# Adjacency blocks 1, 3, 5 and 7 issued on ScalarE's DMA queue, the other loads on SyncE's

## The diff under test

The loop on SyncE's queue keeps blocks 2, 4 and 6 (block 0 is issued ahead of it). ScalarE issues blocks 1, 3, 5 and 7 as the first instructions of its program. The semaphores and the instructions that wait for them stay as they were.

```diff
@@ sync
             sp.dma_start(wcat[0][:, :, :], w0).then_inc(w0_landed, 16)
-            for r in range(1, M):
+            for r in range(2, M, 2):
                 load_block(r)
             sp.dma_start(wcat[1][:, :, :], w1).then_inc(w1_landed, 16)
@@ scalar
+            for r in range(1, M, 2):
+                act.dma_start(A32[:, r, :, :].rearrange("p k i -> p (k i)"), adj_t[r]).then_inc(adj_landed[r], 16)
             act.wait_ge(consts, 7)
             nc.scalar.activation(first_root[:, :], seed[:, :], ACT.Sqrt)
             act.wait_ge(ident_made, 2)
             nc.scalar.activation(ident_bf[:, :], ident[:, :], ACT.Copy).then_inc(ident_made, 1)
```

## The computation

```python
def reference(x, adj, Ws, bias, weight_1):       # x (8, 1024, 128), adj (1024, 1024), float32
    h = relu(layernorm(x))
    L = -(dinv[:, None] * A * dinv[None, :])     # A: adj without its diagonal, dinv = A.sum(1) ** -0.5
    T1 = L @ h
    T2 = 2 * L @ T1 - h
    x = x + h @ Ws[0] + T1 @ Ws[1] + T2 @ Ws[2] + bias
    h = relu(layernorm(x))
    parts = [h, adj @ h, adj @ (adj @ h), adj @ (adj @ (adj @ h))]
    return x + sum(parts[i] @ W[i] for i in range(4))   # W: slices of weight_1, those of equal powers added
```

## Where the time went without the edit

| what | before |
|---|---|
| time, median of 3 runs | 97.45 us (97.15 to 97.6) |
| the profiled execution's own time | 96.89 us |
| its span on the slowest core | 94.9 us (all cores: 93.7 to 94.9) |
| granted TensorE clock | 1.000 (core 5: 0.999) |
| busy: PE, DVE, ACT, POOL | 86.0, 59.1, 39.8, 17.9 us |
| chain that ended last | PE 55%, DVE 19%, ACT 10%, DMA 8%, issue 3%, POOL 2% |
| adjacency loads, issue to landing | 8 of 512 KB, median 10.7 us |

### Its profile

One profiled execution on the slowest core, in us unless ns is written; L12 is line 12 of the kernel. 1 busy time (PEld: TensorE's weight loads), 2 busy tenths in 40 slices (PEclk: granted clock), 3 DMA queues, 4 the chain that ended last, 5 costly groups with the idle time before them and its releaser, 6 DMA issues.

```text
span 94.9 us, 3078 instructions; the slowest of 8 cores (93.7 to 94.9 us)
## 1 busy us (share of the span) xinstructions
PE 86.0 (91%) x1270; PEld 73.9 (78%) x1270; DVE 59.1 (62%) x226; ACT 39.8 (42%) x82; POOL 17.9 (19%) x39
## 2 busy tenths in 40 slices
PE   0997979997997999999997999999999999999990
PEld 0333457886864999889996948958999999999990
DVE  2180789999877994788997776412497085604211
ACT  6000598786635930055302278569275053300000
POOL 2000315223440299200002008113100000000000
PEclk9999999999999999999999999999999999999999
DMA  1979999950000000000000000000000000000421
GB/s 44 258 218 298 311 324 326 342 176 5 7 0 0 0 7 0 0 7 0 3 7 3 0 0 7 0 0 0 7 0 0 7 0 0 7 0 0 112 67 48
DMA packets 3037, 6.15 MB, mean 65 GB/s; under 512 B 336, under 2 KB 1616, under 8 KB 3024
## 3 DMA queue, kind: packets, MB, share of 16 engines
q1 hardware_dynamic: 3024, 5.97, 20.6%
HBM read 5.44 MB, written 0.52 MB: 63 GB/s over the span
## 4 chain that ended last, share of the span: by engine, by line
PE 55%; DVE 19%; ACT 10%; DMA 8%; issue 3%; POOL 2%; SPq 1%; ACTq 0%; DVEq 0%; POOLq 0%
DMA A<-in_adj_dram 8%; PE psW L505 6%; PE psW L502 6%; PE psW L503 6%; ACT ATh L289 6%; DVE ATl L728 4%; PE psT L502 4%; PE psT L505 3%; PE psT L503 3%; DVE ATl L737 3%; PE psY L502 3%; PE psY L505 3%; PE psY L503 3%; ACT Zh L307 3%; POOL AZl L225 2%
## 5 line engine op out<-in xcount | busy, mean ns | idle before, releaser
L502 PE MATMUL psW<-Zh,ATh 128*128 128x128 f16 x132 | 23.8, 219 | 0.0
L505 PE MATMUL psW<-Zl,ATh 128*128 128x128 f16 x132 | 23.8, 219 | 0.0
L503 PE MATMUL psW<-Zh,ATl 128*128 128x128 f16 x132 | 23.8, 219 | 0.0
L505 PEld LDWEIGHTS psW<-Zl,ATh 128*128 128x128 f16 x132 | 12.9, 98 | 0.1
L503 PEld LDWEIGHTS psW<-Zh,ATl 128*128 128x128 f16 x132 | 12.9, 98 | 0.0
L502 PEld LDWEIGHTS psW<-Zh,ATh 128*128 128x128 f16 x132 | 12.9, 98 | 0.0
L502 PE MATMUL psT<-Zh,ATh 128*128 128x128 f16 x72 | 12.5, 219 | 0.0
L503 PE MATMUL psT<-Zh,ATl 128*128 128x128 f16 x72 | 12.5, 219 | 0.0
L505 PE MATMUL psT<-Zl,ATh 128*128 128x128 f16 x72 | 12.5, 219 | 0.0
L289 ACT ACTIVATE ATh<-A,scale 128x1024 f16<-128x1024 f32 x8 | 9.2, 1149 | 6.7 <-DVE scale L709 6.6
L502 PE MATMUL psY<-Zh,ATh 128*128 128x128 f16 x60 | 11.4, 219 | 0.0
(11 more groups left out here) (193 smaller groups left out, 208.3 us busy)
## 6 DMA issues: line engine op xcount, KB each, us to landing
A<-in_adj_dram SPq DMA_DIRECT2D x8, 512.0 KB, 10.7
x_in<-in_x_dram SPq DMA_DIRECT2D x2, 256.0 KB, 3.6
out_dram<-result SPq DMA_DIRECT2D x8, 64.0 KB, 1.8
w_in<-in_L_gnn_weight_dram SPq DMA_DIRECT2D x1, 448.0 KB, 14.6
w_in<-in_L_gnn_Ws_dram SPq DMA_DIRECT2D x1, 192.0 KB, 7.2
bias_b<-in_L_gnn_bias_dram SPq DMA_DIRECT2D x1, 64.0 KB, 14.3
```

Source lines behind the costliest of these rows:

```text
L502: nc.tensor.matmul(y_tile(p, t), h, z[:, k, :], start=first, stop=False)
L503: nc.tensor.matmul(y_tile(p, t), l, z[:, k, :], start=False, stop=False)
L505: last = nc.tensor.matmul(y_tile(p, t), h, zl[:, k, :], start=False, stop=(k == M - 1 and (p != 2 or t % 2 == 1)))
```

## On the chip

The edit cost 5.6% of the run time.

The kernel takes 103.65 us (median of 4 runs, 102.07 to 104.02) against 97.38 us for the kernel before, measured beside it: slower, with a ratio of 1.0556 (95% interval 1.0453 to 1.0658). Every core lost: the spans in the profiled execution (103.88 us) are 98.4 to 101.9 us, where they were 93.7 to 94.9.

What follows compares the result with a forecast made beforehand. Block 0's load was taken to bound the start, everything behind following in order. Its 1.1 to 2.7 us delay and TensorE's 1.0 us overlap, taken together as 1.7 us: 99.1 us, from 98.0 to 100.6.

Steps and rivals of the forecast that it cites:

- an even share: DMA queues: x and block 0 (1.05 MB) get equal bytes beside them; block 0 lands 1.1 to 2.7 us later.
- The prediction's upper figure, 2.6 MB: Bytes moved by block 0's landing if as much else runs ahead as before; at 304 GB/s, block 0 at 11.6 us.
- the second queue's earlier start: Start of loading: ScalarE's queue beginning sooner gives back some of block 0's 1.1 to 2.7 us delay; no size given.
- still come in time: Blocks after block 0: paced by ScalarE and VectorE, so their loads add no delay; no size given.
- The late ident_bf: ScalarE's four issues go first, 0.42 us each: 16 zero-tile matmuls 1.7 us later, gram 0 1.0 us later.
- The base: First nine microseconds, chain that ended last: block 0's load lands at 8.92 us, TensorE's gram of it starts at 8.97.

## Afterwards

### Why the prediction was wrong in size

The direction, slower, was right, and so was the mechanism that was named: the DMA engines are already full when block 0 comes in, a second queue only shares them, so block 0 lands later and all that follows shifts. The size was wrong: 99.1 us forecast, at most 100.6, and 103.65 measured. Two steps failed: how the queues share, and that later blocks would come in time.

**Main cause.** Blocks 1, 3, 5 and 7 went ahead of the data that was needed first. Block 0 landed at 12.35 us instead of 7.8 (medians of the cores) and block 2 at 17.45 us instead of 12.0, on every core behind block 7. The scaling of block 0 on ScalarE then began at 13.97 us instead of 9.62, 4.35 us late, and that of block 2 at 19.70 instead of 14.01, 5.7 us late; the median span grew by 99.75 - 94.1 = 5.65 us. The loss grows with the number of blocks on the second queue: none 97.0 to 97.4 us, block 7 alone 99.28 (1.5% over the kernel before), blocks 1 and 3 100.70 (3.6%), all four 103.65 (5.6%). With all four issued behind ident_bf, so that TensorE started on time, it was still 101.52, with block 0 at 10.8 us and block 2 at 16.5.

**The step that failed: "an even share".** The prediction let the queues share by bytes: 1.05 MB of x and block 0 would have 1.05 MB beside them, and block 0 would land at 10.0 to 11.6 us. The queues took turns by rows instead. x comes in rows of 2 KB and a block in rows of 4 KB, so that ScalarE's queue moved about twice x's bytes while x landed, and 1.55 to 1.75 MB until block 0 was in, where SyncE's moved 1.11 to 1.19; on the slowest core block 0 landed at 12.69 us, after 2.67 MB in all. Between 9.8 and 12.7 us 140 packets of SyncE's queue went beside 138 of ScalarE's. With x loaded in rows of 4 KB block 0 came at 11.15 us instead of 12.35, in one execution, and x and block 1, now of equal rows and bytes, landed within 0.2 us of each other on every core. The Trainium skill says in "DMA: Bandwidth & Descriptors", section "Queues, rings and completion order", that a DMA engine serves its queues in turn, a whole packet from each. The trace agrees in the nearly equal packet counts, of which the profile has one for each row; that section calls 9 to 17 descriptors typical of a packet, and how many rows go in one turn no run here shows. Its section "Issuing engines are not separate DMA queues" says that a second issuer saves the time of issuing alone. The trace agrees: between 9.8 and 12.7 us the two queues moved 309 GB/s, against 304 of one queue between 7.0 and 10.5 us.

The prediction's upper figure, 2.6 MB by the time block 0 is in if as much else runs ahead as before, is near the 2.67 MB that moved, but by luck. By its own numbers it would be 1.05 + 1.05 + 0.75 = 2.85 MB, with block 0 at some 12.4 us. And it was ScalarE's rows, not other loads of SyncE's, that made up the difference: of those only 0.06 MB had gone on the slowest core. Nor did the second queue's earlier start give anything back there: up to 6 us four cores, the slowest among them, moved 77 to 97 GB/s where 147 to 156 had moved before.

**The step that was left out: later blocks "still come in time".** Only block 0 had been worked out by bytes. ScalarE's 512 rows are as many as those of x, block 0 and the first weights together, so all four blocks went ahead of block 2, whose gram waited 1.69 us on the slowest core. With only blocks 1 and 3 on the second queue block 2 landed at 13.55 us and that wait was gone on all cores. From the scaling starts, block 0 makes 4.35 us of the 5.7, and block 2 the other 1.3.

**The late ident_bf.** The start of the 16 zero-tile matmuls, forecast 1.7 us later, was 2.56 us later in the median (5.11 against 2.55): four issues took 2.69 us on the slowest core, and the table load waited behind them. That this delay and block 0's overlap and do not add was right. Alone, with tiny transfers in the blocks' place and a start 1.9 us late, it cost 1.3% (98.61 us). In the change it was covered by the later block 0: the 16 matmuls ended at 10.95 us and block 0 landed at 12.35, and on every core the gram of block 0 still waited 0.5 us or more.

**The base.** The prediction took block 0 at 8.92 us from the slowest core. In the median it landed at 7.8, and TensorE's 16 matmuls ended at 8.1, so that there the matmuls and not the load were last. The slowest core of one execution shows one of two limits that lay 0.3 us apart in the median.

**What stays open.** In the profiled execution two cores fell to a granted clock of 0.50, 1.2 GHz, around TensorE's wait for block 2. On the slower of them the step from that gram to the scaling took 21.88 - 18.84 = 3.0 us, where it took 20.05 - 18.25 = 1.8 on a core without the fall. In three of the four executions of the change the slowest core had a mean clock of 0.983, and they took 103.42 to 104.02 us; the fourth, with every core at 1.0, took 102.07. That is a sign that the clock adds some 1.35 us or more to the time of the slowest core, and that 4.7 of the 6.3 us are there without it, but it rests on one execution. Filling the wait with 6 zero-tile matmuls kept the clock up in the profiled execution and gave 102.96 us, a ratio of 1.0592 against 1.0556, with wide overlap; the filler itself then held the gram back. So the clock's price is not measured. On the median core, whose clock did not fall, the 5.65 us need no part of it. Open too is why four cores moved less than before in the first 6 us.

### What to carry to other kernels

Where the DMA engines are already full, as here at 304 GB/s with one queue and 309 with two, a second queue moves no more bytes; it changes their order. So write down for each load how many rows of the other queue go before it, in rows and not in bytes, and follow every load that something waits for, not only the first. An in-order stream of tiles that is consumed in order is better left on one queue; if it is split, what is needed late must be issued late. Issues placed ahead of an engine's first instruction delay all that waits for that instruction, here TensorE's first matmuls by 2.56 us.

### What the runs showed of the hardware that was not expected

- With the issues placed behind the copy that makes ident_bf, ScalarE's first issue began at 1.61 us, while the table load from 0.80 us (1.28 us long) was still running; placed ahead of the first activation, the four issues took 2.69 us and the table load began only at 3.52.
- The four issues of 512 KB took 2.69 us on ScalarE's queue and those of 8 KB 1.86 us: the last of the large ones alone took 1.285 us where the first took 0.41.
- The granted clock fell on single cores around a wait of TensorE, and not on others with the same program: cores 2 and 7 of the change fell, where the gram of block 2 waited 0.86 and 1.69 us; core 0, where it waited 1.12 us, did not.
- Two queues with rows of unequal length got equal numbers of rows and unequal bytes: with x in rows of 2 KB and the blocks in rows of 4 KB, 1.11 to 1.19 MB on one queue went beside 1.55 to 1.75 MB on the other.
